# Attention and expert layer on 8 cores: the 12 zero products among the scores and value products are taken out

### What does this kernel compute?

```python
def reference(x, Wqkv, Wproj, Wg, bg, Wu, bu, Wd, bd, Wq, keys, down_embed, up_embed):   # x: 4 x 1024 x 128
    xn = layernorm(x)
    # attention (Wproj): 16 heads of 8, rope on Q and K, causal
    scores = where(causal, Q @ K.T / sqrt(8), min)
    attn = softmax(scores) @ V @ Wproj
    # experts: product keys, 4 heads, 8 of 64 + 64 keys
    sim = einsum('btphn,hkpn->pbthk', (xn @ Wq), keys)
    sc, ix = top_k(sim, 8)
    scores, pk = top_k(all pairs of sums, 8)
    w = silu(xn . down_embed[idx]) * softmax(scores)
    experts = sum(w * up_embed[idx])
    mlp = silu(xn @ Wg + bg) * (xn @ Wu + bu) @ Wd + bd
    return x + attn + mlp + experts
```

### Which lines change?

The tasks `fl.0` to `fl.11` are removed from TensorE's list, and with them the code that emits them. The order of all other tasks and their banks stay. For example (`...` where the lists go on):

```diff
-mx.0.9@01 mx.1.2@23 up.0@6 mx.1.3@01 sq.2.1@4 mt.0@5 mx.1.6@23 sq.1.2@6 mx.1.0@45 fl.0 fl.1 wu.2@3 mx.1.8@45
-sc.0.0.1@23 up.1@6 sc.0.0.0@01 mx.1.7@23 mx.1.4@45 sm.2@6 sc.0.1.0@01 pv.0.0 mx.1.5@01 sc.0.3.0@23 mx.2.1@45 up.2@6
-fl.3 mx.1.1@23 mx.1.9@01 sc.0.2.1@45 fl.5 up.3@6 mx.2.0@45 sc.0.1.1@23 sm.3@1 mt.1@6 fl.7 sc.0.4.1@23 mx.2.5@01
-sc.0.2.0@45 pv.0.1 fl.4 mx.3.6@23 sc.0.3.1@01 mx.2.4@45 pv.0.2 sc.0.4.0@23 mx.2.2@01 pv.0.3 sc.1.1.0@45 mx.2.6@01
-sc.1.1.1@23 ac.2@6 sc.1.0.1@45 pv.0.4 sc.1.2.1@01 sc.1.0.0@45 mx.2.3@23 fl.6 ac.0 mx.2.7@01 sc.1.2.0@23 sc.1.3.1@45
-fl.2 pv.1.0 mx.2.9@01 sc.1.3.0@23 mx.3.3@45 ac.3 mt.2@1 sc.1.4.0@23 pv.1.1 mx.3.7@23 mx.3.0@01 sc.1.4.1@45 pv.1.2
...
-mx.3.9@01 sc.2.1.0@23 fl.9 fl.10 fl.8 sl.0.1@5 sc.2.3.1@01 sl.0.0@3 mt.3@4 pv.2.1
-sc.2.4.1@01 sc.2.4.0@23 pv.2.2 fl.11 pv.2.3 sc.3.0.0@01 sc.3.0.1@45 ac.8.1 pv.2.4 sc.3.1.1@23 sc.3.1.0@01
...
+mx.3.9@01 sc.2.1.0@23 sl.0.1@5 sc.2.3.1@01 sl.0.0@3 mt.3@4 pv.2.1 sc.2.4.1@01 sc.2.4.0@23 pv.2.2 pv.2.3 sc.3.0.0@01
...
-                elif kind == "fl":
-                    w.wait_ge(done["z0"], rank("z0"))
-                    first = FILLED[task]
-                    if first and QUAD_BEFORE[task]:
-                        s = QUAD_BEFORE[task][-1][0] // SETS
-                        for c in range(YPARTS):
-                            w.wait_ge(done["Yc"], rank("Yc", s, c))
-                    t_.matmul(ybank[:, :], zero_cols[:, 0:P], zero_cols[:, :], start=first, stop=first,
-                              skip_group_check=True).then_inc(out_sem, 1)
```

More of the change, by code:

```diff
@@ L121 @@
-sc.1.1.1@23 ac.2@6 sc.1.0.1@45 pv.0.4 sc.1.2.1@01 sc.1.0.0@45 mx.2.3@23 fl.6 ac.0 mx.2.7@01 sc.1.2.0@23 sc.1.3.1@45
-fl.2 pv.1.0 mx.2.9@01 sc.1.3.0@23 mx.3.3@45 ac.3 mt.2@1 sc.1.4.0@23 pv.1.1 mx.3.7@23 mx.3.0@01 sc.1.4.1@45 pv.1.2
-mx.3.8@01 sc.2.0.1@45 pv.1.3 sc.2.1.1@23 sc.2.2.0@45 pv.1.4 mx.3.5@01 sc.2.0.0@23 ac.1 mx.3.2@45 mx.3.1@23
-sc.2.2.1@01 pv.2.0 sc.2.3.0@45 mx.3.9@01 sc.2.1.0@23 fl.9 fl.10 fl.8 sl.0.1@5 sc.2.3.1@01 sl.0.0@3 mt.3@4 pv.2.1
-sc.2.4.1@01 sc.2.4.0@23 pv.2.2 fl.11 pv.2.3 sc.3.0.0@01 sc.3.0.1@45 ac.8.1 pv.2.4 sc.3.1.1@23 sc.3.1.0@01
@@ L126 @@
-sc.3.3.1@45 pv.3.0 sc.3.2.0@23 pv.3.1 sc.3.2.1@45 sc.3.3.0@01 ct.2@2 ct.1@3 pv.3.2 sc.3.4.0@01 sc.3.4.1@45 pv.3.3
-ct.0@3 ct.3@0 pv.3.4 ac.6 sl.1.1@0 sl.1.0@4 ac.4 ac.7 ac.5 ac.9.1 ac.8.0 ac.9.0
+mx.0.9@01 mx.1.2@23 up.0@6 mx.1.3@01 sq.2.1@4 mt.0@5 mx.1.6@23 sq.1.2@6 mx.1.0@45 wu.2@3 mx.1.8@45 sc.0.0.1@23
+up.1@6 sc.0.0.0@01 mx.1.7@23 mx.1.4@45 sm.2@6 sc.0.1.0@01 pv.0.0 mx.1.5@01 sc.0.3.0@23 mx.2.1@45 up.2@6 mx.1.1@23
+mx.1.9@01 sc.0.2.1@45 up.3@6 mx.2.0@45 sc.0.1.1@23 sm.3@1 mt.1@6 sc.0.4.1@23 mx.2.5@01 sc.0.2.0@45 pv.0.1 mx.3.6@23
@@ new lines @@
+sc.0.3.1@01 mx.2.4@45 pv.0.2 sc.0.4.0@23 mx.2.2@01 pv.0.3 sc.1.1.0@45 mx.2.6@01 sc.1.1.1@23 ac.2@6 sc.1.0.1@45
+pv.0.4 sc.1.2.1@01 sc.1.0.0@45 mx.2.3@23 ac.0 mx.2.7@01 sc.1.2.0@23 sc.1.3.1@45 pv.1.0 mx.2.9@01 sc.1.3.0@23
+mx.3.3@45 ac.3 mt.2@1 sc.1.4.0@23 pv.1.1 mx.3.7@23 mx.3.0@01 sc.1.4.1@45 pv.1.2 mx.3.8@01 sc.2.0.1@45 pv.1.3
+sc.2.1.1@23 sc.2.2.0@45 pv.1.4 mx.3.5@01 sc.2.0.0@23 ac.1 mx.3.2@45 mx.3.1@23 sc.2.2.1@01 pv.2.0 sc.2.3.0@45
+mx.3.9@01 sc.2.1.0@23 sl.0.1@5 sc.2.3.1@01 sl.0.0@3 mt.3@4 pv.2.1 sc.2.4.1@01 sc.2.4.0@23 pv.2.2 pv.2.3 sc.3.0.0@01
@@ L128 @@
+sc.3.0.1@45 ac.8.1 pv.2.4 sc.3.1.1@23 sc.3.1.0@01 sc.3.3.1@45 pv.3.0 sc.3.2.0@23 pv.3.1 sc.3.2.1@45 sc.3.3.0@01
+ct.2@2 ct.1@3 pv.3.2 sc.3.4.0@01 sc.3.4.1@45 pv.3.3 ct.0@3 ct.3@0 pv.3.4 ac.6 sl.1.1@0 sl.1.0@4 ac.4 ac.7 ac.5
+ac.9.1 ac.8.0 ac.9.0
 """
@@ L240 @@
 PV_FIRST = {s: min((t for t in PE_TASKS if t[0] == "pv" and t[1] // SETS == s), key=RANK.get) for s in range(SETS)}
-QUAD_BEFORE = {t: [q[1:] for q in PE_TASKS[:n] if q[0] == "pv"] for n, t in enumerate(PE_TASKS) if t[0] == "fl"}
-FILLED = {t: len(q) % (len(QUADS) // SETS) == 0 for t, q in QUAD_BEFORE.items()}
-assert all(len(q) < len(QUADS) for q in QUAD_BEFORE.values())
 def build(nc, dram, out):
```

### What does the profiler show before the change?

How to read it: one execution, slowest core, us unless ns; L and a number is a source line. 1 busy time by engine, 2 the same in 40 slices (tenths; PEclk the granted TensorE clock), 3 DMA queues, 4 the chain that set the end, 5 groups by cost and what they waited for, 6 DMA issues and landing times.

```text
span 116.6 us, 3070 instructions; the slowest of 8 cores (115.6 to 116.6 us)
## 1 busy us (share of the span) xinstructions
PE 111.0 (95%) x1262; PEld 65.1 (56%) x1262; DVE 88.1 (76%) x186; ACT 79.9 (68%) x132; POOL 62.5 (54%) x94
## 2 busy tenths in 40 slices
PE   5999999999999999999998999999999999999990
PEld 2345765655566545436643678455574655576980
DVE  5683887749999998999999998998988567044211
ACT  4435474894633858888786788978889899975600
POOL 8782459598002031339996358994791779700000
PEclk9999999999999999999999999999999999999999
DMA  2999960000000000000000000000000000000002
GB/s 57 248 297 290 301 232 6 0 8 0 0 0 6 0 0 8 0 3 6 0 6 4 2 6 0 0 8 3 0 6 0 0 14 0 6 0 0 6 0 90
DMA packets 2494, 4.69 MB, mean 40 GB/s; under 512 B 432, under 2 KB 1072, under 8 KB 2480
## 3 DMA queue, kind: packets, MB, share of 16 engines
q1 hardware_dynamic: 2064, 3.84, 10.6%
q10 hardware_dynamic: 416, 0.66, 2.4%
HBM read 4.17 MB, written 0.26 MB: 38 GB/s over the span
## 4 chain that ended last, share of the span: by engine, by line
PE 80%; DVE 13%; ACT 2%; issue 2%
PE ybank L1081 13%; PE banks L1014 10%; PE banks L1116 9%; PE banks L1050 8%; PE banks L921 8%; PE banks L999 8%; DVE pmax L844 6%; PE banks L1032 3%; PE banks L951 3%; PE banks L1061 3%; PE banks L953 2%; PE banks L955 2%; PE banks L976 2%; DVE pT L828 2%; PE banks L1097 2%
## 5 line engine op out<-in xcount | busy, mean ns | idle before, releaser
L844 DVE TENSOR_REDUCE pmax<-banks 128x2 f32<-128x1024 f32 (+1 forms) x40 | 47.8, 1220 | 4.7 <-PE banks L1032 2.7
L697 ACT ACTIVATE pT<-banks 128x896 f32<-128x896 f32 (+1 forms) x40 | 36.3, 937 | 7.4 <-PE banks L1061 7.2
L574 POOL TENSOR_TENSOR ssum<-sim 128x512 f32<-128x512 f32 x16 | 18.5, 1159 | 8.1 <-DVE wsum L879 8.1
L1081 PE MATMUL ybank<-pT,vaug 128*32 128x512 f32 (+7 forms) x256 | 19.8, 413 | 0.0
L1014 PE MATMUL banks<-ks,qs 24*128 24x512 f32 (+2 forms) x96 | 17.3, 433 | 0.8 <-ACT qs L653 0.2
L1050 PE MATMUL banks<-qs,ks 26*128 26x512 f32 (+7 forms) x128 | 17.1, 355 | 0.3 <-DVE pmax L844 0.3
L879 DVE SCALAR_TENSOR_TENSOR wsum<-ssum,best,wsum 128x512 f32<-128x512 f32 x16 | 14.1, 889 | 0.0
L1050 PEld LDWEIGHTS banks<-qs,ks 26*128 26x128 f32 x128 | 9.7, 182 | 7.8 <-ACT pT L697 3.3
L1014 PEld LDWEIGHTS banks<-ks,qs 32*128 32x128 f32 (+1 forms) x96 | 7.8, 182 | 10.3 <-DVE pmax L844 3.6
L999 PE MATMUL banks<-xnT,ffn_in 128*128 128x512 f32 x24 | 12.5, 621 | 0.0
L740 ACT ACTIVATE wsum<-ssum,wbias 128x512 f32<-128x512 f32 x16 | 11.3, 715 | 0.2 <-POOL ssum L574 0.2
(11 more groups left out here) (115 smaller groups left out, 183.8 us busy)
## 6 DMA issues: line engine op xcount, KB each, us to landing
ffn_in<-in_ffn_in SPq DMA_DIRECT2D x1, 768.0 KB, 9.7
ffn_out<-in_ffn_out SPq DMA_DIRECT2D x1, 640.0 KB, 10.1
pT<-in_x SPq DMA_DIRECT2D x2, 256.0 KB, 4.3
pT<-in_rope ACTq DMA_DIRECT2D x1, 512.0 KB, 7.5
pT<-in_rope SPq DMA_DIRECT2D x1, 512.0 KB, 9.7
simw<-in_simw SPq DMA_DIRECT2D x1, 384.0 KB, 8.0
res<-in_own SPq DMA_DIRECT2D x1, 256.0 KB, 10.2
out<-res SPq DMA_DIRECT2D x1, 256.0 KB, 2.0
```

The lines of the kernel that those rows point to most:

```text
L574: g.tensor_tensor(ssum[:, m % NSS, :, :], s[:, h, 0:XI].unsqueeze(2).to_broadcast([P, XI, NKEYS]), s[:, RH + h:RH + h + 1, :].to_broadcast ...
L697: a_.activation(pT[:, q % NPT, heads[0]:heads[-1] + 1, 0:cols.shape[2]], cols, ACT.Exp, scale=SCALE)\
L844: v.tensor_reduce(dst, pair(("mx", h, k)).rearrange("p b (s w) -> p b s w", w=wd), axis=AX.X, op=ALU.max).then_inc(out_sem, 1)
L1081: ins = t_.matmul(ybank[VS * j:VS * (j + 1), q0:TQ], vaug[:, kt, v0:v0 + VS], pT[:, q % NPT, j, at:at + TQ - q0], start=task == PV_FIRST[s ...
```

### How fast was the old version?

| | |
|---|---|
| time, median of 3 runs | 118.62 us (118.39 to 118.65) |
| profiled execution, its own time | 118.39 us |
| span of its slowest core, the one profiled | 116.6 us (cores: 115.6 to 116.6) |
| busy TensorE / VectorE / ScalarE / GpSimd | 111.0 / 88.1 / 79.9 / 62.5 us |
| granted TensorE clock, each stretch from 44 to 109 us | 1.00 |
| busy in 88 to 96 us: TensorE / VectorE / ScalarE | 8.00 / 5.16 / 7.41 us |
| the 12 zero products, duration of one by its record | 379 to 390 ns |
| their first and last start | 45.5 and 94.3 us |

### What was expected?

It took the path between 45 and 95 us as TensorE, VectorE and ScalarE sharing seven PSUM banks. Terms of 0.1 to 0.4, 0.1 and 0.2 us summed to 0.4 to 0.7, part lost to exponentials: 118.2 us, range 117.4 to 119.0.

### What happened to the run time?

Run time went down by 1.2%.

| | before | after |
|---|---|---|
| time, median of 4 runs | 118.50 us (118.39 to 118.65) | 117.17 us (116.94 to 117.23) |
| ratio | 1 | 0.9883, interval 0.9863 to 0.9903 |
| profiled execution, its own time | 118.39 us | 117.17 us |
| span of the profiled core | 116.6 us | 115.3 us |

A forecast was written before the change was run, and what follows sets the result against it.

The forecast's parts named there:

- a sum of 0.4 to 0.7 for TensorE's time: Gain in us from the eight products before 79.28 us, the three at 89.19 and the one at 94.32, before losses.
- TensorE, VectorE and ScalarE hand the banks round, and the time is where nothing else holds.: Between 45 and 95 us three engines share seven PSUM banks; TensorE's time counts only where nothing else holds it.
- Eight of the twelve stand ahead of 79 us: Products ahead of VectorE's maxima at 79.28 us: freed time mostly becomes TensorE waiting for a bank; 0.1 to 0.4 us.
- Brings the maxima forward a little where VectorE had waited for TensorE.: Other effect of the eight products ahead of 79.28 us: VectorE's maxima come slightly earlier; within their 0.1 to 0.4 us.
- The three in a row at 89 us free next to nothing: Three products at 89.19 us free 0.76 us at most, but scores behind wait for VectorE's maximum; counted 0.1 us.
- the last one 0.2 us: Product at 94.32 us, where TensorE alone is the limit to the end: 0.2 us.
- Part of it is lost to ScalarE's exponentials.: Part of the 0.4 to 0.7 us is lost as exponentials fill ScalarE in the same stage; no size given.
- The slower end: the clock falls after a pause of TensorE.: Without products, waits for VectorE halve TensorE's granted clock for a time; held unlikely; slower given 0.20.
- the price of about 1.2 us: Cost of the clock fall: 1.5 us of work at half clock would end at about 119.7 us.

### Why the prediction missed: about half of the gain came from an order that it had not looked at

The prediction was 118.2 us, 117.4 to 119.0; 117.17 us was measured. The side, faster, was right; the size was not: it forecast 0.3 us, from a sum of 0.4 to 0.7 for TensorE's time, and 1.33 us came.

**The main cause of the outcome.** The gain has two parts of about the same size. About 0.6 us is an operation of VectorE that no longer waits for GpSimd, and this is what the prediction lacked. At 59.8 us VectorE's operation on the expert sums had started 0.1 us behind GpSimd's product of gate and up and taken 1.72 us; with the zero products gone it starts 0.1 us ahead and takes 0.74 us. With all twelve products kept and only GpSimd's operation moved away the kernel took 117.85 us (0.9946 of before); with only the one product ahead of this stretch taken out it took 117.63 us (0.9916); with both the products gone and GpSimd's operation moved 117.18 us, no better than the change alone. The other part is what the twelve products held of TensorE's time: 0.67 us, the difference of the two kernels with GpSimd's operation moved.

The Trainium skill, page "SBUF — State Buffer", section "Who interferes with whom", says that a VectorE instruction with two SBUF inputs contends with a GpSimd instruction that reads SBUF, and that "Issue order, not op shape, decides who blocks." The trace agrees with both: the two operations have two tensors in SBUF as inputs; 1.72 against 0.74 us for the one and 1.28 against 1.77 us for the other depend on a lead of 0.1 us; the maxima, which read PSUM, took 1.2 us beside GpSimd's operations and without them.

Point by point:

- *TensorE, VectorE and ScalarE hand the banks round, and the time is where nothing else holds.* Incomplete: GpSimd was missing among the engines that can hold the path.
- *Eight of the twelve stand ahead of 79 us; "I count 0.1 to 0.4 us for them".* This is the step that failed. Up to the maximum that starts at 78.03 us the trace of core 5 shows 1.15 us: 0.99 in the stretch from 51 to 60 us and 0.16 at 73 us. Of the 0.99 us, 0.66 is the collision (10.56 us between two maxima before, 9.90 with only GpSimd's operation moved) and 0.33 the products (9.57 without them). So TensorE's share of these eight was 0.49 us, just over the term's upper end, and the collision was not in the sum at all. The trace of before held the sign: of VectorE's sixteen operations of this shape the median took 744 ns and the longest 1757 ns. Two were that long on its slowest core, at 59.81 and 96.33 us; the second stayed as long after the change (1.77 us on core 5) and TensorE didn't wait behind it, so the row alone doesn't tell what one costs.
- *"Brings the maxima forward a little where VectorE had waited for TensorE."* That happened, and the maxima came 0.2 us earlier against the start of the stretch. What it set off in the order of the two engines was worth more than its own length.
- *The three in a row at 89 us free next to nothing, since the scores behind them wait for VectorE: 0.1 us; the last one 0.2 us.* Near, on the profiled core. The four put back cost 0.26 us together (117.43 against 117.17 us, with intervals that overlap); in the two traces the way from the last maximum to the transposed maxima behind the three is 2.53 us before and 2.50 after (core 5, by the chain of waits: 88.93 to 91.46, 87.75 to 90.25), so 0.03 us is theirs and 0.24 the last one's.
- *Part of it is lost to ScalarE's exponentials.* Not on cores 1, 5 and 7, where each lead stayed to the end (1.44 us at the last operation of core 5, the profiled one). On cores 0, 2 and 3 TensorE waited 0.22 to 0.30 us for an exponential near 94 us, and the way from the last maximum to the end was about 0.1 us longer than on core 5 (24.26 to 24.32 against 24.20 us); on cores 4 and 6 it waited 0.48 to 0.55 us for a transfer and lost 0.3 to 0.4 us. So the step was right in kind, but it took nothing from the core that set the time of this execution.
- *The slower end: the clock falls after a pause of TensorE.* It didn't here: the clock was 0.994 or more on every core. But it was nearer than the 0.2 and the price of about 1.2 us said. With one of the products put back into the changed kernel, TensorE paused for 0.90 to 0.93 us on every core of the profiled execution, and three of the eight fell to half clock for about 30 us and spanned 12 to 13 us more; the whole kernel took 131.06 us, and three to six cores had a lowered mean clock in each of its six executions. The same kernel with GpSimd's operation moved had no such pause, kept the full clock and took 117.18 us.

What stays open: why of eight cores with the same pause three fall and five don't, and whether the changed kernel owes its full clock to the lead of 0.11 us alone. A kernel with the pause and nothing else of the collision wasn't tried. Nor is the pause shown to be the only way to a fall: with all twelve products kept and GpSimd's operation moved, one of seven executions took 130.66 us with four cores of one die at a mean clock of 0.84 to 0.87, and the traced execution of that kernel, at full clock, had no pause of even 0.3 us between 40 and 110 us. Why that one fell isn't known.

### What carries over to other kernels?

When work is taken off one engine, list the operations of VectorE and GpSimd that both read SBUF within a few tenths of a microsecond of each other: a small shift can turn which of them waits, and here that was worth about as much as all the work taken out. An operation that takes twice the median of its shape is the mark to look for, and its place on the path says whether it matters. Order the two lists so that such operations can't meet, rather than leave it to 0.1 us. And when a filler is taken out, look at the granted clock of every core in every execution: here a pause of 0.57 us did no harm and one of 0.93 us stood ahead of a fall on three cores of eight.

### What did the runs show of the hardware?

- Between VectorE's scalar_tensor_tensor (128x512 f32, two inputs in SBUF) and GpSimd's tensor_tensor of the same size, the second to start is stretched: 0.74 to 1.72 us for VectorE, 1.28 to 1.77 us for GpSimd.
- In one kernel TensorE paused for 0.90 to 0.93 us on all eight cores near 62 us. On three of them a stretch of about 30 us at the lower clock level followed, and that cost 12 to 13 us of the span (128.1 to 128.8 beside 115.6 to 116.4 us); five kept their clock. A pause of 0.30 to 0.33 us in the same place of the kernel before, and one of 0.57 us near 46 us in the changed kernel, were followed by no fall.
- A zero product of 0.39 us of its own costs 0 to 0.24 us of the profiled core's time here, by where it stands, as long as it turns no order; where it turned the order of the other two engines, taking it out gave 0.82 us.
